# Reordered correlation, mixing and weight-split jobs, and straight-line routed tiles, in a gated attention and expert kernel

## The edit

The last correlation sum is issued ahead of all product jobs, and the value bias product behind it. The softmax row leaves unnormalised: exp writes it straight into `crow`, the wrapped part is written by a second DMA, and the sum of each row is spread over partitions by a small matmul; its reciprocal goes into the gate that multiplies the mix, and GpSimd scales the bias row by the sum (`bobs`). The mixes wait for single circulant parts. Mix 2 has banks 2 and 3 and stands ahead of the first up; mix 3 stands ahead of the third up. Low halves 8 to 15 stand in pairs between other work. Transposes, logits and routing steps stand a unit later, and the routed tiles are straight code on every engine.

```diff
-PIECES = [0] * 3 + [1] * 7 + [0] * 2 + [1] * 5 + [2] * 22 + [0] + [1] * 8
+XT_AT = (3, 5, 8)
+PIECES = [0] * 3 + [1] * 8 + [0] * 2 + [1] * 5 + [2] * 21 + [1] + [1] * 8
+        def mixbank(b):
+            return (4, 6, 2, 6)[b]
-        def routed_tiles(eng, body):
-            with eng.Fori(0, LOOPW) as i:
-                for j in range(RR):
-                    body(i, j, j % RR > 0)
-            for j in range(LOOPW * RR, WIDE):
-                body(0, j, j > LOOPW * RR)
-            for j in range(WIDE, TILES):
-                body(0, j, True)
+        def routed_tiles(body):
+            for j in range(TILES):
+                body(0, j, j > 0)
# SyncE
-            sp.dma_start(crow_d[:, 0:SKEW - 1], crow[:, 0:SKEW - 1]).then_inc(s.crow_out, 16)
-            sp.wait_ge(s.crow_out, 16)
+            sp.dma_start(crow_d[:, P - 1:SKEW - 1], crow[:, P - 1:SKEW - 1]).then_inc(s.crow_out, 16)
+            sp.dma_start(crow_d[:, 0:P - 1], crow[:, L:SKEW - 1]).then_inc(s.crow_out, 16)
+            sp.wait_ge(s.crow_out, 32)
# GpSimd
+            pool.wait_ge(s.gb_ready, 1)
+            pool.wait_ge(s.sums_ready, 1)
+            for b in range(B):
+                pool.tensor_scalar(bobs[:, b, :], bob, spread[:, b:b + 1], 2.0 / P, ALU.mult, ALU.mult).then_inc(s.bobs_ready, 1)
...
             normalise(1)
+            normalise(2)
             residual(0)
-            normalise(2)
+            normalise(3)
             residual(1)
-            normalise(3)
# TensorE (valuebias: the bias products, formerly the end of outproducts)
+            def softmaxsums():
+                pe.wait_ge(s.diag_ready, 1)
+                mm(ps[:, 1, 4:4 + B], ones[0:B, :], diag, start=True, stop=True).then_inc(s.sums_done, 1)
             outproducts()
             for b in range(B - 1):
                 gsumjob(b)
-            ujob(0)
             gsumjob(B - 1).then_inc(s.gsum_done, 1)
-            for q in range(1, NT // 2):
+            valuebias()
+            for q in range(NT // 2):
                 ujob(q)
+                if q == 4:
+                    softmaxsums()
             def mixjob(b):
...
-                mm(ps[:, bank, :], ones, bob.rearrange("p (a d) -> p a d", a=1).to_broadcast([P, 2, D]),
+                pe.wait_ge(s.bobs_ready, b + 1)
+                mm(ps[:, bank, :], ones, bobs[:, b:b + 1, :].to_broadcast([P, 2, D]),
...
-                pe.wait_ge(s.circ_ready, 3 * (b + 1))
                 for h in range(2):
...
+                    pe.wait_ge(s.circ_ready, 3 * b + 1 + 2 * h)
...
             mixjob(1)
             xtpair(0, 0)
             xtpair(0, 1)
-            for m in range(AHEAD):
-                up(m)
             mixjob(2)
+            up(0)
+            up(1)
+            mixjob(3)
+            pe.wait_ge(s.x2_ready, 3 * TB)
+            up(2)
             for m in range(UNITS_A):
...
                 down(m)
-                if m == 1:
-                    mixjob(3)
-                if m in (3, 5, 7):
...
+                if m in XT_AT:
...
-                if m == 8:
+                if m == 9:
                     logits()
# ScalarE
-            act.wait_ge(s.wvo_done, 1)
-            act.copy(wvo.rearrange("p k d -> p (k d)"), ps[:, 6, :]).then_inc(s.wvo_ready, 1)
             act.wait_ge(s.small_in, 80)
             act.activation(gates[:, 2:4], gates[:, 0:2], ACT.Tanh).then_inc(s.gate_done, 1)
             for p in range(SHORT, RING):
                 high(p)
+            act.wait_ge(s.wvo_done, 1)
+            act.copy(wvo.rearrange("p k d -> p (k d)"), ps[:, 6, :]).then_inc(s.wvo_ready, 1)
...
-            act.activation(pen, cm, ACT.Exp, ..., accum_out=sml[:, 2:3]).then_inc(s.exp_done, 1)
+            act.activation(crow[:, P - 1:SKEW - 1], cm, ACT.Exp, ..., accum_out=sml[:, 2:3]).then_inc(s.crow_ready, 1)
# VectorE
-            v.wait_ge(s.ubias_done, 1)
-            v.tensor_copy(ubias, ps[:, 7, 0:D]).then_inc(s.ubias_ready, 1)
-            v.wait_ge(s.ubias_ready, 1)
             v.wait_ge(s.gate_done, 1)
-            link(v.tensor_tensor(bob, bob, ubias, ALU.add))
-            v.tensor_scalar(bob, bob, 2.0 / P, None, ALU.mult).then_inc(s.gb_ready, 1)
...
+            v.wait_ge(s.ubias_done, 1)
+            v.tensor_tensor(bob, bob, ps[:, 7, 0:D], ALU.add).then_inc(s.gb_ready, 1)
             uevac(0)
-            v.wait_ge(s.exp_done, 1)
-            link(v.reciprocal(sml[:, 3:4], sml[:, 2:3]))
-            link(v.tensor_scalar(crow[:, P - 1:SKEW - 1], pen, sml[:, 3:4], None, ALU.mult))
-            v.tensor_copy(crow[:, 0:P - 1], crow[:, L:SKEW - 1]).then_inc(s.crow_ready, 1)
+            v.wait_ge(s.crow_ready, 2)
+            v.tensor_scalar(diag, identf[0:B, 0:B], sml[:, 2:3], None, ALU.mult).then_inc(s.diag_ready, 1)
             uevac(1)
+            v.wait_ge(s.sums_done, 1)
+            v.tensor_copy(spread, ps[:, 1, 4:4 + B]).then_inc(s.sums_ready, 1)
+            link(v.reciprocal(gplus, ps[:, 1, 4:4 + B]))
+            link(v.tensor_scalar(gplus, gplus, gates[:, 2:3], 0.5, ALU.mult, ALU.mult))
+            link(v.tensor_scalar(gminus, gplus, -1.0, None, ALU.mult))
+            for p in range(RING, RING + 2):
+                low(p)
             uevac(2)
-            for p in range(RING, RING + SHORT):
-                low(p)
             uevac(3)
-            for p in range(RING + SHORT, FRONT):
-                low(p)
...
-            for b in range(B):
-                circulant(b)
+            circulant(0)
+            circulant(1)
+            for p in range(RING + 2, RING + 4):
+                low(p)
             mixed(0)
             norm2_first()
+            for p in range(RING + 4, RING + 6):
+                low(p)
             xtlow(0, 0)
             xtlow(0, 1)
+            circulant(2)
             mixed(1)
+            circulant(3)
+            for p in range(RING + 6, FRONT):
+                low(p)
+            mixed(2)
+            split(0, 0)
+            split(0, 1)
             norm2(1)
-            for m in range(AHEAD):
-                split(0, m)
+            mixed(3)
+            split(0, 2)
             for m in range(UNITS_A):
...
-                if m in (0, 2):
-                    mixed(2 + m // 2)
-                if m in (1, 3):
-                    norm2(2 + m // 2)
+                if m in (0, 1):
+                    norm2(2 + m)
```

More of the change, by code:

```diff
@@ L103, in build_kernel @@
         tok = sb("tok", [P, NT], I32)
+        sums = sb("sums", [P, 16])
         place = sb("place", [P, NT, 2], U32)
@@ L126, in build_kernel @@
         craw = r6[:, 0:B * L].rearrange("p (b j) -> p b j", b=B)
+        bobs = region(1)[:, 2 * KD * 6 * P:2 * KD * 6 * P + B * D].rearrange("p (b d) -> p b d", b=B)
         circ = r5[:, 0:B * SKEW].rearrange("p (b j) -> p b j", b=B)
@@ L154, in build_kernel @@
         sml = gates[0:B, 4:8]
+        gplus, gminus, spread, diag = sums[:, 0:4], sums[:, 4:8], sums[:, 8:12], sums[0:B, 12:16]
         top8 = rstd[0:B, 0:2, :].rearrange("p a b -> p (a b)")
@@ L196, in build_kernel @@
         yslot_d = nc.dram_tensor("yslot_d", [SLOTS, D], F32).ap()
-        names = ("x_in0 x_in1 x_in2 x_in3 w_in w2_in b_in ctx_in0 ctx_in1 ctx_in2 ctx_in3 bvb_ready small_in const_ready prod_done wkq_ready zbias_done zbias_ready v1_done wvo_done ubias_done wvo_ready ubias_ready "
+        names = ("x_in0 x_in1 x_in2 x_in3 w_in w2_in b_in ctx_in0 ctx_in1 ctx_in2 ctx_in3 bvb_ready small_in const_ready prod_done wkq_ready zbias_done zbias_ready v1_done wvo_done ubias_done wvo_ready "
                  "z_done z_taken xn_first xn_ready xnt_done xnt_taken band_done band_taken u_done u_taken csum_done "
                  "band_out0 band_out1 band_out2 band_out3 skew_in0 skew_in1 skew_in2 skew_in3 gsum_done chain crow_ready crow_out circ_ready mix_done x2_ready "
-                 "sb_ready circ_in0 circ_in1 circ_in2 circ_in3 gb_ready norm_req z_half xnt_half band_half u_half xnt_more exp_req exp_done gate_done "
+                 "sb_ready circ_in0 circ_in1 circ_in2 circ_in3 gb_ready norm_req z_half xnt_half band_half u_half xnt_more exp_req diag_ready sums_done sums_ready bobs_ready gate_done "
                  "rstd_req pool_chain newton_done norm_lead norm_first norm_ready yn_out0 yn_out1 xt_done xt_high xt_taken scaled base_done raw_done sig_req "
@@ L286, in tile_of @@
             return (c // 2 + NT // 2) % NT
-        LOOPW = (WIDE - RR - 1) // RR
-        def routed_tiles(eng, body):
-            with eng.Fori(0, LOOPW) as i:
-                for j in range(RR):
-                    body(i, j, j % RR > 0)
-            for j in range(LOOPW * RR, WIDE):
-                body(0, j, j > LOOPW * RR)
-            for j in range(WIDE, TILES):
-                body(0, j, True)
+        def routed_tiles(body):
+            for j in range(TILES):
+                body(0, j, j > 0)
         def width(j):
@@ L377, in sbody @@
                 store(i, j)
-            routed_tiles(sp, sbody)
+            routed_tiles(sbody)
             def out(n, to, done):
```

(108 more changed lines are left out.)

## The computation

```python
corr = irfft(rfft(q) * conj(rfft(k)), n=L)            # per head and channel
mean_value = corr.mean(axis=(1, 2))                   # (B, L)
_, index = top_k(mean_value.mean(axis=0), 6)
tmp_corr = softmax(mean_value[:, index])
agg = sum(roll(v, index[i]) * tmp_corr[:, i] for i in range(6))
x = x + tanh(g_xattn) * (agg @ Wo.T + bo)
# then, on y = layernorm(x): two shared experts, 8 routed experts, top 2 per token
x = x + tanh(g_ffn) * (y + shared(y) + routed(y))
```

## Baseline

| what | value |
|---|---|
| median of 3 runs | 519.38 us |
| the profiled execution's own time | 520.13 us |
| its span | 518.4 us |
| TensorE matmul busy | 482.1 us (93%) |
| VectorE busy | 267.8 us (52%) |
| ScalarE busy | 263.1 us (51%) |
| GpSimd busy | 155.2 us (30%) |
| chain that ended last, TensorE's share | 79% |
| TensorE busy 56 to 68, 68 to 78, 78 to 88 us | 11.87, 5.83, 6.18 us |
| granted clock there | 1.00, 0.83, 0.93 |
| TensorE busy 100 to 128, 128 to 165 us | 25.26, 32.46 us |
| TensorE busy 165 to 265, 275 to 410 us | 99.05, 134.52 us |

### Profiler output for the unedited kernel

One profiled execution on the slowest core, in us unless ns is written; L12 is line 12 of the kernel. 1 busy time (PEld: TensorE's weight loads), 2 busy tenths in 40 slices (PEclk: granted clock), 3 DMA queues, 4 the chain that ended last, 5 costly groups with the idle time before them and its releaser, 6 DMA issues.

```text
span 518.4 us, 10829 instructions
## 1 busy us (share of the span) xinstructions
PE 482.1 (93%) x3700; PEld 368.4 (71%) x3701; DVE 267.8 (52%) x596; ACT 263.1 (51%) x517; POOL 155.2 (30%) x262
## 2 busy tenths in 40 slices
PE   5999967989988999999999999999999999999983
PEld 4566743556655666668888888888989987775662
DVE  3865898466558998756333233333223222224665
ACT  1455251426435888866554545555545544445440
POOL 2650000658300687633111121111110011006772
PEclk9999988899989999999999999999999999999997
DMA  7923553104211586452011111111110121102443
GB/s 230 349 77 109 176 164 108 40 29 120 69 34 58 143 276 194 143 165 82 22 45 58 40 45 56 40 47 54 40 51 32 32 62 33 32 23 83 143 148 126
DMA packets 31805, 48.96 MB, mean 94 GB/s; under 512 B 5908, under 2 KB 16180, under 8 KB 31768
## 3 DMA queue, kind: packets, MB, share of 16 engines
q1 hardware_dynamic: 25032, 36.85, 22.3%
q0 software_dynamic: 5072, 11.47, 7.8%
q10 hardware_dynamic: 1664, 0.15, 0.2%
HBM read 37.79 MB, written 10.66 MB: 93 GB/s over the span
## 4 chain that ended last, share of the span: by engine, by line
PE 79%; DVE 11%; ACT 3%; issue 3%; POOL 2%; DMA 2%; SPq 0%; POOLq 0%; DVEq 0%
PE ps L793 21%; PE ps L810 20%; PE ps L712 13%; PE ps L732 11%; PE ps L588 3%; PE ps L605 2%; PE ps L747 2%; DVE xres L1408 1%; DVE xres L1237 1%; PE ps L559 1%; POOL rt L514 1%; PE ps L655 1%; DVE hs L1266 1%; ACT hs L965 1%; ACT ps L962 1%
## 5 line engine op out<-in xcount | busy, mean ns | idle before, releaser
L1266 DVE SCALAR_TENSOR_TENSOR hs<-ps,hs 128x512 f16<-128x512 f32 (+1 forms) x156 | 100.3, 643 | 212.6 <-ACT hs L965 212.4
L962 ACT ACTIVATE ps<-ps 128x512 f32<-128x512 f32 (+1 forms) x156 | 84.9, 544 | 119.1 <-PE ps L712 71.0
L793 PE MATMUL ps<-rt,wr 128*128 128x256 f16 (+1 forms) x1104 | 121.1, 257 | 3.9 <-issue 2.6
L965 ACT ACTIVATE hs<-ps 128x512 f16<-128x512 f32 (+1 forms) x156 | 87.1, 559 | 63.9 <-PE ps L810 61.7
L810 PE MATMUL ps<-wr,hs 128*128 x936 | 117.0, 273 | 0.1
L793 PEld LDWEIGHTS ps<-rt,wr 128*128 x1104 | 97.6, 98 | 18.3 <-issue 7.1
L810 PEld LDWEIGHTS ps<-wr,hs 128*128 128x128 f16 x936 | 88.9, 98 | 12.4 <-issue 0.6
L506 POOL DMA_INDIRECT rt<-yn_d,gidx x39 | 37.7, 966 | 182.6 <-PE ps L747 175.8
L712 PE MATMUL ps<-xt,wr 128*128 128x512 f16 x192 | 50.4, 404 | 2.3 <-DVE xt L1260 2.3
L494 POOL DMA_INDIRECT tok_d<-tok,place x32 | 35.9, 1122 | 47.1 <-DVE place L1365 37.6
L732 PE MATMUL ps<-wr,hs 128*128 128x256 f16 x384 | 47.6, 274 | 2.2 <-DVE xres L1408 2.2
(11 more groups left out here) (224 smaller groups left out, 439.8 us busy)
## 6 DMA issues: line engine op xcount, KB each, us to landing
stage<-in_W SPq DMA_DIRECT2D x48, 256.0 KB, 2.9
wr<-in_W SPq DMA_DIRECT2D x32, 256.0 KB, 3.6
yslot_d<-stage SPq DMA_DIRECT2D x16, 256.0 KB, 2.1
xres<-in_x SPq DMA_DIRECT2D x4, 512.0 KB, 10.3
wr<-in_ctxT SPq DMA_DIRECT2D x4, 512.0 KB, 10.6
yn_d<-wr POOLq DMA_DIRECT2D x4, 512.0 KB, 3.5
out_y<-xres SPq DMA_DIRECT2D x3, 512.0 KB, 3.3
band_d<-wr SPq DMA_DIRECT2D x4, 320.0 KB, 2.2
```

Of the source, the lines that this page charges most:

```text
L793: last = mm(ps[:, n % RH, f * cols:(f + 1) * cols], wtile(w, a, k, (FU * g + f) * P, P), xst[:, j % RR, c, k, 0:cols], start=(m == 0), sto ...
L962: act.activation(ps[:, n % RH, 0:cols], ps[:, n % RH, 0:cols], ACT.Gelu, scale=1.0 / (SC * SC)).then_inc(s.g_ready, 1)
L965: act.activation(hs[:, n % RH, 0, 0:cols], ps[:, n % RH, 0:cols], ACT.Copy, scale=SC).then_inc(s.hi_done, 1)
L1266: v.scalar_tensor_tensor(out=hs[:, n % RH, 1, 0:cols], in0=ps[:, n % RH, 0:cols], scalar=SC, in1=hs[:, n % RH, 0, 0:cols], op0=ALU.mult, o ...
```

## On the chip

New time over old: 0.9744, so faster.

The kernel after the change takes 507.58 us (median of 6 runs, 505.12 to 508.22) against 519.84 us before (6 runs). The ratio of the runs is 0.9744, 95% interval 0.9722 to 0.9766; the two medians are 12.3 us apart, which would be a ratio of 0.9764. The profiled execution took 508.22 us with a span of 506.5 us, 11.9 us less than the span before.

What follows compares the result with a forecast made beforehand. TensorE waits on other engines from 52 to about 110 us, then is nearly always busy, so early savings stay. 519.4 - 6.5 - 1.0 = 511.9 us, with some given back 512.3, range 508.5 to 516.5.

Steps and rivals of the forecast that it cites:

- the gain up to down job 1: Front and mixes: down job 1 with all mixes done ends near 102 to 104 us instead of 109.5, about 6.5 us.
- the term for the loop: Routed tiles: six passes each have one group of 1.48 us instead of 1.31; unrolling saves 1.0 us.
- given back: Routing chain: some of the saving is lost again, taking the forecast from 511.9 to 512.3 us.
- The last correlation sum and the lag row go earlier: Front: sum starts near 52 us (was 54.54), lag row leaves near 59 (61.45), first mix starts near 71 (73.30).
- VectorE's blocks of statistics come sooner too: VectorE's statistics: earlier blocks may remove another 1 us of stalls, not counted in the sum.
- The way to the other side, 523 us: Mix 2 waits for a late circulant at low clock, splits are held up, straight code starves engines; slower overall 0.06.

## Afterwards

### Why the prediction was wrong

The prediction was 512.3 us, 508.5 to 516.5; measured were 507.58 us. The direction was right, and so was the size of the gain up to down job 1, though not all of its reasons; the gain behind that point was left out of the sum, and the term for the loop was too small. The span fell by 11.9 us where 7.1 were forecast; of the 4.8 us between them 3.7 lie behind down job 1, 0.4 are what the forecast took off as given back, 0.8 are the loop, and 0.6 more at the front stand against 0.7 us of later start.

**The main cause of the gain** is where mixes 2 and 3 and low halves 8 to 15 with the circulants stand. With both put back the kernel took 517.34 us, 9.8 of the 12.3 us, with the mixes alone put back 512.83, with the low halves and circulants alone 510.83, against 507.58 after and 519.84 before.

- *The last correlation sum and the lag row go earlier, so the first mix starts sooner.* The row did leave 2.0 us sooner, but it was no part of the cause: with the row, the order of the sums and the bias as before, and all else new, the kernel took 505.80 us. VectorE made the first circulant right behind the last evacuation of the product jobs in either case, so the row was waited for by nobody. What brought the first mix forward, by 1.7 us measured from the last band matmul, was the clearing of VectorE's list around that evacuation: with the low halves and circulants at their old places it came 2.0 us later again. By the clock it started at 72.27 us where 71 was forecast, 0.7 of that because the inputs landed later; VectorE began to mix the first block's rows 2.6 us sooner (74.19 us in place of 76.79), where 3 to 4 were forecast. The prediction named the row and the list and did not tell them apart; the profile before could have, as the circulants stood there without idle time behind four low halves that began at 69.88 us, while the row's loads had been issued from 62.96 us on.
- *Down job 1 with all mixes done ends at 102 to 104 us, 6.5 us sooner.* It ended at 103.1 us against 109.5. This size held. The mixes stand where TensorE had waited between the transposes and the first up, and take the low clock there: 12 matmuls of the first two ups took 2.59 us, where 18 of three ups had taken 6.83.
- *"VectorE's blocks of statistics come sooner too, which may take another 1 us of stalls away", and "some of it given back in the routing chain".* **This is the step that failed.** From down job 1 to the first routed matmul another 3.7 us went, at equal busy time (125.54 and 125.45 us), and nothing was given back. TensorE's waits for mixed rows and for transposes (1.0 and 0.8 us) went with the mixes: with mixes 2 and 3 put back alone both returned. A third, of 0.5 us ahead of the logits, returned with neither the mixes nor the steps put back alone. The 2.1 us at the opening of a block went by the shift of the routing steps by one unit, which the prediction left out of the sum altogether: with the steps at the old units TensorE waited 1.8 us there again, and 1.6 us for GpSimd's normalised rows. That kernel took 510.50 us, 2.9 us more by the medians and 1.9 by the ratios to the kernel before in each batch; its trace shows only 1.1 us, but its clock stayed at full speed over two groups that took 1.7 us longer after the change, so at equal clock the shift is worth an estimated 2.8 us.
- *Six passes of the loop at 0.17 us make 1.0 us.* The loop was right and its size was not. With the loop put back alone the routed tiles took 224.7 us against 222.8: 1.9 us. The group of 1.48 us was taken for a slow one. It is as fast as its like and only starts behind an empty engine, so that it does not overlap the group ahead; one such group stands at the entry of the straight code too. The 0.11 to 0.21 us of idle time ahead of it were not counted. Five seams make some 1.5 us and the entry 0.5, where TensorE waited 0.74 us for VectorE and waits 0.23 us in straight code.
- *The way to the other side, 523 us: mix 2 waits for a circulant made behind the transposed evacuations, at low clock.* This happened, and the gain came all the same. The first weights of mix 2 waited for the circulant that VectorE began at 85.14 us, behind those evacuations, in the profile after:

```profile
85.61 0.50 PEld L675 LDWEIGHTS ps<-wr 128*128 128x128 f32 x2 [1.60 <-DVE wr L1234]
```

Its first two pairs of matmuls took 1.92 and 1.52 us for 1.02 at full clock, 1.4 us more together. The last of the evacuations ended at 85.2 us, so the first up could have started near there and stood behind mix 2 until 89.5. But mix 2 has to be done somewhere, and with all the changes together the stretch from the first mix to down job 1 still became 5.4 us shorter. In the straight code TensorE waited for no other engine.

Put together from the traces: 7.1 us to down job 1, 3.7 behind it, 1.8 in the routed tiles, less 0.7 us by which the profiled execution after started later, make 11.9 us of span. By the parts, the places of mixes, low halves and circulants make 8.8 us of the 10.8 ahead of the routed tiles, the shift of the steps an estimated 2.8, and the new row takes 0.7 back, which makes 10.9.

The Trainium skill, "Perfetto Trace Analysis", section "Optimization Strategy", says that where the most contended engine changes from stretch to stretch, interleaving the stretches may help. The traces agree: two mixes out of the stretch where TensorE is nearly always busy, and low halves out of the list that the first mix waits for, account for 8.8 of the 10.8 us won ahead of the routed tiles.

### What to carry to other kernels

For each transfer or row that is made earlier, look at what the consumer's engine does just ahead of it: if it has no idle time there, the earlier arrival is worth nothing, and what counts is that engine's list. When a dense engine's start is pulled forward, walk through all later waits of the old trace and ask for each whether its releaser moves as well; here they were worth 3.7 us beside the 7.1 us of the front itself. A loop's seam is the whole period less the sum of its groups, and a group that looks slow behind idle time may only have lost its overlap. Before two effects are added up from traces, compare the clock of the stretches; here one stretch that ran at full clock in one trace and not in another looked like 1.6 us of interaction.

### What was not expected of the hardware

The same wait of 2.0 us for the routing totals was followed by a different clock. After the change the stretch around its end, from 139 us, had a mean granted clock of 0.89, that is partly at 1.2 instead of 2.4 GHz, and with the routing steps back it had 1.00. Stretches of the two kernels (first after, then with the steps back):

```profile
139.00:155.00 16.00, 14.35 (x92) 0.89 0.14 35
```

```profile
139.20:155.00 15.80, 11.99 (x87) 1.00 0.18 50
```

TensorE had waited longer in the 20 us before in the second, 1.6 us against 0.2. (It was also busy for less of the second stretch, but by a wait of 1.8 us that comes behind the groups below.) The timeline has the two job groups behind the wait, after the change and then with the steps back:

```profile
140.72 2.44 PE L752 MATMUL ps<-wr,hs 128*128 128x256 f16 x12
142.96 2.21 PE L732 MATMUL ps<-xt,wr 128*128 128x512 f16 x6
```

```profile
141.45 1.47 PE L752 MATMUL ps<-wr,hs 128*128 128x256 f16 x12
142.75 1.46 PE L732 MATMUL ps<-xt,wr 128*128 128x512 f16 x6
```

That is 0.97 + 0.75 = 1.7 us, and it can't be read off the length of the wait ahead of it. With mixes 2 and 3 put back the two groups took 1.47 and 1.46 us as well; in the other traces, the one before the change among them, they took 4.4 to 4.7 us together. Whether this goes with the kernel or with the single execution is not shown, as each kernel has one trace. The Trainium skill, "TensorE: Matmul & The Clock Gate", section "What's actually happening", says that the throttled clock is the default and activity releases it; each fall named here came behind a wait, but not every wait brought one.

The end of a hardware loop's pass costs 0.28 us on TensorE: a pass of 16 groups of 1.31 us and two of 0.44 would take 21.84 us and took 22.12 in the kernel before. It is 0.11 us of idle time and 0.17 us of lost overlap between the groups on either side. The Trainium skill, "Advanced Engine Details and Errata", section "Control Flow Timing", has about 108 ns for a compare-and-branch; the measured idle time at a seam was 0.11 to 0.21 us, so the shortest are near that figure, and the lost overlap comes on top.
